# Normalised rows, exponential, gating and mixing of a fused attention and expert layer moved to other engines and other places in the slot

### What is the reference?

```python
h = tok(x, W, b, cls_token, pos_embedding, gamma, beta)       # patches @ W + b, + pos, layernorm, * gamma + beta
h = concatenate([h, txt], axis=1)                             # [32, 69, 256]
# attention on n = layernorm(h)
scores = einsum('bqhd,bkhd->bhqk', n @ Wq, n @ Wk) * 0.125 + position_bias
h = h + einsum('bhqk,bkhd->bqhd', softmax(scores), n @ Wv).reshape(B, S, 1024) @ Wo
# experts on n = layernorm(h)
topv, topi = top_k(n @ gate_w, 2); w = softmax(topv)
s = silu(einsum('bnd,edr->bner', n, Wu)) * einsum('bnd,edr->bner', n, Wv)
h = h + (the two kept experts' s @ Wo, weighted by w)
```

### What does the change do?

Rows of both layernorms leave POOL. At the head of slot 2 ACT does two tiles of the experts' rows (as scale and bias) and DVE the third; at the head of slot 4 ACT does the patch rows and DVE the text rows. ACT's exponential stands right behind K's copy in every slot but slot 5, ahead of the copy of the transposed probabilities. DVE does the gating product (`u`) of slots 3 and 4 ahead of the softmax sum. In slot 6 two of the four mixing products (`mix`) stand ahead of the transposed probabilities instead of one. In the prologue the low parts of the first weight pieces are on DVE instead of POOL, the class rows are done in three parts, and loads and fillers are reordered; in the tail the expert weights' transpose, the gating exponential and the low parts move forward, and short fillers are added on PE. The diff, cut to its core:

```diff
-        0: ([("yback", k - 1, 0), ("yback", k - 1, 1)] + qk + [("wob", k, 0)], [("wob", k, 1)] + v),
+        0: (qk[:1] + [("yback", k - 1, 0), ("yback", k - 1, 1)] + qk[1:] + [("wob", k, 0)], [("wob", k, 1)] + v),
         1: (qk + [("aback", k, 0), ("aback", k, 1)], tok + v),
         2: (qk, v + [("xb", k, 0), ("xb", k, 1)]),
         3: (qk + [("logit", k, 0), ("u", k, 0), ("v", k, 0)], [("u", k, 1), ("v", k, 1)] + v),
         4: (qk + [("u", k, 2), ("v", k, 2)], [("u", k, 3), ("v", k, 3)] + v),
         5: (v + xf + [("woa", a, 0)] + qk, [("woa", a, 1)]),
-        6: (qk[:1] + [("wT", k, 0)] + qk[1:] + [("mix", k, 0)],
-            [("mix", k, 1)] + v[:1] + [("mix", k, 2)] + v[1:] + [("mix", k, 3)]),
+        6: (qk[:1] + [("wT", k, 0)] + qk[1:] + [("mix", k, 0), ("mix", k, 1)],
+            v[:1] + [("mix", k, 2)] + v[1:] + [("mix", k, 3)]),
...
-    ("v", 1), ("u", 2), ("v", 2), ("u", 3), ("v", 3), ("wT", 0), ("mix", 0), ("mix", 1), ("mix", 2), ("mix", 3))]
+    ("v", 1), ("u", 2), ("v", 2), ("wT", 0), ("u", 3), ("v", 3), ("mix", 0), ("mix", 1), ("mix", 2), ("mix", 3))]
...
-        lo_at = {(-1, 6): [3, 4], (-1, 7): [5], **later}
+        lo_at = {(-1, 6): [3], (-1, 7): [4], (0, 0): [5, 6], **{k: v for k, v in later.items() if k != (0, 0)}}
...
-        def split(i):
-
-            return (piece_split_pool, i + 1) if i < 2 else (piece_split, i - 1)
+        def reuses(i):
+
+            return i - STAGES if i > STAGES + 3 else i - STAGES - 1
 
         def staged(i):
             shape = pieces[i][1].shape
-            buffer = act_f[:].rearrange("p t c -> p (t c)") if i % STAGES == 2 else stage[:, i % STAGES, :]
+            if i == STAGES:
+                buffer = xt[1][:].rearrange("p k n -> p (k n)")
+            else:
+                place = i if i < STAGES else (i - 1) % STAGES
+                buffer = act_f[:].rearrange("p t c -> p (t c)") if place == 2 else stage[:, place, :]
...
+            sp.dma_start(pos_of[0], posx[0:P, :]).then_inc(pos_loaded[0], 16)
             sp.dma_start(xt[1][:], xp[1]).then_inc(x_loaded[1], 16)
+            sp.dma_start(pos_of[1], posx[P % NPATCH:P % NPATCH + P, :]).then_inc(pos_loaded[1], 16)
+            sp.dma_start(onehot_sb, onehot).then_inc(table_consts, 16)
+            sp.dma_start(table_sb, table).then_inc(table_consts, 16)
...
-                    pe.wait_ge(ln_out["front"], g + 1)
-                    if g == 0:
-                        pe.wait_ge(first_rows_dve, 1)
-                        pe.wait_ge(first_rows_act, 1)
+                    pe.wait_ge(ln_out["front"], 2 * g + 2)
...
-                    pe.wait_ge(ln_out["back"], g + 1)
+                    pe.wait_ge(ln_out["back"], 2 * g + 2)
...
+            def rows_back(g, tiles):
+                act.wait_ge(ln_shift["back"], g + 1)
+                w = ln["back"]
+                for t in tiles:
+                    last = act.activation(xn[:, t, :], h_res[g % 2][:, t, :], ACT.Identity,
+                                          bias=w["nm"][0:RT, t:t + 1], scale=w["rs"][0:RT, t:t + 1])
+                return last
+
+            def rows_front(g, t):
+                act.wait_ge(ln_shift["front"], g + 1)
+                w = ln["front"]
+                act.activation(xn_tok[t % 2][:], tokx[t % 2][:], ACT.Identity, bias=w["nm"][:, t % 2:t % 2 + 1],
+                               scale=w["rs"][:, t % 2:t % 2 + 1]).then_inc(ln_out["front"], 1)
...
-            act.wait_ge(first_shift, 1)
-            act.activation(xn_tok[1][:], tokx[1][:], ACT.Identity, bias=first_shift_of[:], scale=ln["front"]["rs"][:, 1:2])\
-               .then_inc(first_rows_act, 1)
+            rows_front(0, 1)
...
+                    if back and n == 2:
+                        rows_back(b - 1, (0, 1)).then_inc(ln_out["back"], 1)
+                    if front and n == 4:
+                        rows_front(b + 1, b + 2)
                     if alive(m):
                         act.wait_ge(ctx_done, m + 1)
                         act.copy(ctxT[0][:, m % PAIRS, :], psC[:, 0, 0:COLS]).then_inc(ctx_hi, 1)
                     waiting = alive(m + 2)
                     for j in first:
                         dense(*j)
-                        if waiting and (j[0], j[2]) in (("wob", 0), ("u", 0), ("u", 2), ("xf", 1)):
+                        if waiting and (j[0] == "k" or (j[0], j[2]) == ("xf", 1)):
                             exp(m + 2)
                             waiting = False
+                    if waiting:
+                        exp(m + 2)
+                    if back and n == 7:
+                        high_part(b - 1, 2)
+                        high_part(b - 1, 3)
                     if alive(m + 1):
                         act.wait_ge(probsT_done, m + 2)
                         at_least(act, ctx_done, m + 1)
                         act.copy(PT[:], psT[0:S, :, 0:COLS]).then_inc(probsT_ready, 1)
-                    if waiting:
-                        exp(m + 2)
                     if back and n == 4:
-                        act.wait_ge(top_less, b)
-                        act.activation(gate[:], gate[:], ACT.Exp).then_inc(logit_exp, 1)
+                        gate_exp(b - 1)
...
+            def shift_of(kind, g):
+                w, n = ln[kind], P if kind == "front" else RT
+                dve.wait_ge(ln_rstd[kind], g + 1)
+                dve.scalar_tensor_tensor(w["nm"][0:n, :], w["mv"][0:n, :, 0], -1.0, w["rs"][0:n, :],
+                                         ALU.mult, ALU.mult).then_inc(ln_shift[kind], 1)
+
+            def rows_back(g, t):
+                w = ln["back"]
+                return dve.tensor_scalar(xn[:, t, :], h_res[g % 2][:, t, :], w["mv"][0:RT, t, 0:1], w["rs"][0:RT, t:t + 1],
+                                         ALU.subtract, ALU.mult)
+
+            def rows_text():
+                w = ln["front"]
+                dve.tensor_scalar(xn_text[:], text[:], w["mv"][:, 2, 0:1], w["rs"][:, 2:3],
+                                  ALU.subtract, ALU.mult).then_inc(ln_out["front"], 1)
...
-            piece(2)
-            dve.wait_ge(ln_rstd["front"], 1)
-            dve.scalar_tensor_tensor(first_shift_of[:], w["mv"][:, 1, 0:1], -1.0, w["rs"][:, 1:2],
-                                     ALU.mult, ALU.mult).then_inc(first_shift, 1)
-            dve.tensor_scalar(xn_tok[0][:], tokx[0][:], w["mv"][:, 0, 0:1], w["rs"][:, 0:1],
-                              ALU.subtract, ALU.mult).then_inc(first_rows_dve, 1)
+            piece(0)
+            shift_of("front", 0)
+            dve.tensor_scalar(xn_tok[0][:], tokx[0][:], w["mv"][:, 0, 0:1], w["rs"][:, 0:1], ALU.subtract, ALU.mult)
+            rows_text()
...
+            piece(1)
+            piece(2)
...
+                    before_sum = first + [j for j in second if j[0] == "u"]
+                    behind_sum = [j for j in second if j[0] != "u"]
+                    if back and n == 2:
+                        shift_of("back", b - 1)
+                        rows_back(b - 1, 2).then_inc(ln_out["back"], 1)
+                    if front and n == 4:
+                        shift_of("front", b + 1)
+                        rows_text()
...
-                    for j in first:
+                        tok_stats(tile)
+                    for j in before_sum[:len(first)]:
...
+                    for j in before_sum[len(first):]:
+                        dense(*j)
+                    for i in lo_at.get((b, n), ()):
+                        piece(i)
                     if alive(m + 2):
                         dve.wait_ge(exp_done, m + 3)
                         dve.tensor_reduce(sm[m % 2][:], prob[m % 2][:], AX.X, ALU.add).then_inc(sum_ready, 1)
...
-                        front_stats(b + 1, tiles)
-                    for j in second:
+                        front_stats(b + 1, (tile,))
+                    for j in behind_sum:
...
-            def normalise_back(g):
-                w = ln["back"]
-                pool.wait_ge(ln_rstd["back"], g + 1)
-                for t in range(TILES):
-                    last = pool.tensor_scalar(xn[:, t, :], h_res[g % 2][:, t, :], w["mv"][0:RT, t, 0:1],
-                                              w["rs"][0:RT, t:t + 1], ALU.subtract, ALU.mult)
-                last.then_inc(ln_out["back"], 1)
-
-            def normalise_front(g, tiles):
-                w = ln["front"]
-                pool.wait_ge(ln_rstd["front"], g + 1)
-                for t in tiles:
-                    pool.tensor_scalar(xn_tok[t % 2][:], tokx[t % 2][:], w["mv"][:, t % 2, 0:1], w["rs"][:, t % 2:t % 2 + 1],
-                                       ALU.subtract, ALU.mult)
-                pool.tensor_scalar(xn_text[:], text[:], w["mv"][:, 2, 0:1], w["rs"][:, 2:3],
-                                   ALU.subtract, ALU.mult).then_inc(ln_out["front"], 1)
...
-            def piece(i):
-                pool.wait_ge(piece_hi, i + 1)
```

(97 more changed lines are left out.)

74 lines of the change are left out of this document (37 added, 37 removed).

### What did one profiled run look like?

The page is one execution under the profiler, slowest core; times in us unless marked ns, Lnnn a source line. Parts: engine busy times, 40 slices in busy tenths (PEclk is TensorE's granted clock), DMA queues, the critical chain, the costliest instruction groups (busy, mean ns, idle before and its releaser), DMA issues.

```text
span 623.7 us, 13812 instructions
## 1 busy us (share of the span) xinstructions
PE 560.3 (90%) x5478; PEld 516.8 (83%) x5478; DVE 322.4 (52%) x781; ACT 285.9 (46%) x679; POOL 270.1 (43%) x277
## 2 busy tenths in 40 slices
PE   8498889899998999989998999989998999979985
PEld 6387788789898879889898988979797998969884
DVE  2646656755355543565345553655446543536344
ACT  2146556545434544446433554445444454435322
POOL 3533634653425633544426534346426534344212
PEclk8779889989798988989798897989799997979788
DMA  7353121100011000200011000200010000100000
GB/s 242 52 177 115 44 62 60 35 19 1 1 47 43 11 1 11 69 12 10 1 46 43 11 2 1 79 9 11 2 29 21 6 2 1 38 1 1 2 19 18
DMA packets 15217, 21.12 MB, mean 34 GB/s; under 512 B 2432, under 2 KB 11538, under 8 KB 15122
## 3 DMA queue, kind: packets, MB, share of 16 engines
q1 hardware_dynamic: 14238, 19.36, 10.7%
q10 hardware_dynamic: 916, 0.88, 0.6%
HBM read 16.16 MB, written 5.13 MB: 34 GB/s over the span
## 4 chain that ended last, share of the span: by engine, by line
PE 64%; DVE 12%; POOL 9%; issue 6%; ACT 5%; DMA 1%; DVEq 1%; ACTq 1%; POOLq 0%
PE psD L417 15%; PE psD L418 12%; PE psD L419 12%; PE psS L529 6%; PE psC L551 5%; POOL xn L1123 4%; PE psT L539 4%; PE psD L461 2%; DVE sm L1092 2%; POOL prob L1201 2%; ACT prob L704 2%; DMA pos_rows<-posx 1%; DVE prob L1064 1%; DVE mx L1069 1%; ACT V L674 1%
## 5 line engine op out<-in xcount | busy, mean ns | idle before, releaser
L1214 POOL TENSOR_TENSOR prob<-prob,rc 69x552 f32<-69x552 f32 x64 | 72.3, 1130 | 179.6 <-DVE rc L1094 179.6
L417 PE MATMUL psD<-XT_hi,Wqkv_hi 128*128 128x276 f32 x384 | 134.5, 350 | 16.4 <-DVE act_f L843 8.2
L418 PE MATMUL psD<-XT_lo,Wqkv_hi 128*128 128x276 f32 x384 | 121.3, 316 | 0.0
L419 PE MATMUL psD<-XT_hi,Wqkv_lo 128*128 128x276 f32 x384 | 121.1, 315 | 0.0
L1201 POOL TENSOR_TENSOR prob<-prob,mx 69x552 f32<-69x552 f32 x64 | 70.9, 1108 | 111.6 <-DVE mx L1069 111.6
L417 PEld LDWEIGHTS psD<-XT_hi,Wqkv_hi 128*128 128x128 f32 x384 | 81.2, 211 | 25.6 <-DVE act_f L843 9.4
L418 PEld LDWEIGHTS psD<-XT_lo,Wqkv_hi 128*128 128x128 f32 x384 | 82.4, 215 | 0.0
L419 PEld LDWEIGHTS psD<-XT_hi,Wqkv_lo 128*128 128x128 f32 x384 | 82.2, 214 | 0.0
L1092 DVE TENSOR_REDUCE sm<-prob 69x8 f32<-69x552 f32 x64 | 46.1, 720 | 61.5 <-ACT prob L704 61.4
L1064 DVE TENSOR_TENSOR prob<-psS,bias 69x552 f32<-69x552 f32 x64 | 46.5, 726 | 58.9 <-PE psS L529 58.9
L551 PE MATMUL psC<-PT,V 69*64 69x69 f32 x1024 | 49.9, 244 | 9.0 <-ACT V L674 8.9
(11 more groups left out here) (209 smaller groups left out, 1211.2 us busy)
## 6 DMA issues: line engine op xcount, KB each, us to landing
xt<-xp SPq DMA_DIRECT2D x9, 384.0 KB, 3.1
stage<-wqkv SPq DMA_DIRECT2D x6, 384.0 KB, 4.7
out<-act_f SPq DMA_DIRECT2D x7, 276.0 KB
h_res<-h SPq DMA_DIRECT2D x4, 276.0 KB
xt<-h SPq DMA_DIRECT2D x4, 276.0 KB
text<-txt SPq DMA_DIRECT2D x8, 128.0 KB, 2.1
h<-txt SPq DMA_DIRECT2D x8, 128.0 KB
pos_rows<-posx SPq DMA_DIRECT2D x7, 128.0 KB, 2.4
```

What stands on the lines that cost most here:

```text
L417: pe.matmul(out_ap, w[0], x[0], start=first, stop=False)
L418: pe.matmul(out_ap, w[0], x[1], start=False, stop=False)
L419: return pe.matmul(out_ap, w[1], x[0], start=False, stop=last)
L1214: pool.tensor_tensor(pr[:], pr[:], rc[m % 2][:].unsqueeze(2).to_broadcast((S, 2 * GB, S)), ALU.mult).then_inc(probs_ready, 1)
```

### What were the times without the change?

| what | before |
|---|---|
| time, median of 3 | 626.78 us |
| profiled execution, its own time | 625.87 us |
| its span | 623.7 us |
| PE busy | 560.3 us (90%) |
| PE weight loads busy | 516.8 us (83%) |
| DVE busy | 322.4 us (52%) |
| ACT busy | 285.9 us (46%) |
| POOL busy | 270.1 us (43%) |
| granted TensorE clock, mean | 0.909 |

### Faster or slower?

Change in run time: -6.2%.

The changed kernel took 588.04 us (median of four runs, 586.41 to 592.07), the kernel before beside it 627.52 us. The ratio is 0.938, 95% interval 0.933 to 0.943: faster by 6.2%. The profiled execution's span fell from 623.7 to 584.7 us, by 39.0 us.

The account below looks back on a forecast made before the run. TensorE, busy 90% of the span, was taken as the bound, with gains only from waits and half-clock stretches: seven bodies at 5.4 us, plus prologue 3 and tail 1, less 6, gave 36 us, so 591 us (572 to 612).

Parts of the forecast that it names:

- The chain: Slot 2: tiles on POOL delay softmax, exponential and V's copy; moving them returns 2.3 us per body.
- The step: Slot 6: two mixing products ahead of the sum and an earlier exponential remove the 1.4 us wait; 2.7 us per body.
- lost clock per body: Half-speed stretches in each body: about 0.9 us lost after slot 2's wait, 3.5 us after slot 6's.
- The gating term: Slots 3 and 4: gating behind the softmax sum costs 0.8 us per body; 0.4 us counted as gain.
- The new waits at the slots' heads: Slots 2 and 4: ACT and DVE wait for POOL's reciprocal root; 6 us deducted in all.
- the forecast's case of a slower kernel: Slot-head waits delay bank copies 2 us per body and lower the clock in two new places: about 640 us; chance 0.05.
- The start: Prologue: the 7.7 us wait shrinks by about 3 us without weight splitting on POOL.
- The tail: End of the kernel: the tail gives 1 us.

### Why was the prediction right?

The forecast was 591 us (572 to 612), and 588.04 us was measured. The sign and the mechanism in the loop were right; that the total was so close is luck, since two wrong terms cancelled: the loop gave more than forecast, and the start lost time where a gain was forecast.

**Main cause.** The kernel became faster because GpSimd no longer normalises rows between its softmax steps. With the loop's rows alone put back on GpSimd the kernel took 614.95 us, 27 us more than the changed kernel; with everything in the loop put back it took 617.41 us, and with only the rows moved then 589.11 us, 28 us less. The chain is the one forecast: three tiles held GpSimd for 3.85 us, the softmax subtraction stood behind them, then the exponential, then the copy of V whose PSUM bank the next transpose needed. In the kernel before, behind the tiles that began at 188.50 us:

```profile
192.32 1.10 POOL L1201 TENSOR_TENSOR prob<-prob,mx 69x552 f32<-69x552 f32 x1
...
193.46 0.66 ACT L704 ACTIVATE prob<-prob 69x552 f32<-69x552 f32 x1 [1.75 <-POOL prob L1201]
...
194.03 0.56 ACT L674 COPY V<-psD 69x512 f32<-69x512 f32 x1
...
194.65 0.46 PE L446 MATMUL psD<-ident,xn 92*128 92x92 f32 x3 [1.72 <-ACT V L674]
```

This wait, 10.3 us in six bodies before, is 0.8 us after; in the last body, behind them, it is still 1.6 us. With the loop's rows alone put back it is 9.0 us, but there TensorE's wait for the gating product grew as well, from 5.4 to 12.6 us: in one body GpSimd's rows of slot 4 made the exponential late, which now stands ahead of ScalarE's tanh for gating, and TensorE waited 2.0 us. That way was not in the forecast, and no run took the rows of slot 2 and of slot 4 apart.

**Slot 6.** The step said that two mixing products ahead of the sum, with the exponential earlier, remove the wait of 1.4 us. It is gone, but either edit does it: with one mixing product put back the kernel took 593.09 us, with the exponential put back 585.27 us, and the wait is 1.0 us in six bodies with the first and absent with the second; with both at their old places (gating and the weights' low parts too) it is back, 8.2 us in six bodies. Together with gating these edits are worth 18.3 us (589.11 us with the rows alone, 570.78 us with all but the weights' low parts changed).

**The clock was mis-sized.** The forecast counted 4.4 us of lost clock per body, took back about 2 us of it, and gave each body 5.4 us less nearly 1 us for new waits. A body gained 7.7 us: from 71.5 to 63.8 us. Over six bodies TensorE was idle for 19.0 us less, and the same matmuls were busy for 27.1 us less (4.5 us per body), since the granted clock went from 0.92 to 1.00. It did not come back in part: from 132.2 to 514.9 us it never fell. Slot 2's loss had also been read too low: the forecast's window ended at 198 us with 0.9 us lost, but the clock was still 0.61 from 198 to 200 us, and the whole stretch lost 1.7 us. The Trainium skill (TensorE: Matmul & The Clock Gate, Terms) puts the penalty of throttled time at that time multiplied by one minus the clock's ratio; as an estimate by that page, 0.92 over 428.8 us gives 34.3 us. The trace shows 27.1 us as busy time, so the Trainium skill's figure is an upper bound here. Added up over stretches of 2 us, where the rounding of 0.92 plays no part, the loss is 32.5 us. Matmuls of 276 columns follow each other every 0.13 us at the upper level and every 0.23 us at the lower, a little less than twice, which goes the same way.

**The gating term gave nothing.** 0.4 us per body was counted for gating ahead of the sum. TensorE waited 4.8 us for that product in the six bodies before and 5.4 us after.

**The new waits at the slots' heads cost little in the loop.** 6 us were deducted for them, and the forecast's case of a slower kernel rested on them. They are there: in six bodies VectorE waits 8.1 us for GpSimd's root and ScalarE 16.4 us for VectorE's shift. TensorE's wait for the copy of Q, which stands behind ScalarE's rows, is 1.8 us in all six bodies. In the start the moved rows may cost more: with the rest of the loop at its old order, the first experts' transpose came at 118.2 us with the rows moved and at 115.4 us without; what makes these 2.8 us stays open.

**The start had the wrong sign.** A gain of 3 us was forecast. The first patch transposes do come earlier, at 21.5 instead of 27.6 us. But the first transpose of the experts' rows, in the next body, came at 132.2 instead of 121.2 us, 11.0 us later. The step that failed is that the diff's move of the weights' low parts ahead of the softmax sum was not priced at all. VectorE works in order; it waited up to 5.0 us for ScalarE's high part, which stayed at the end of the slot, and the finished exponential waited with it. VectorE's waits for the high parts in the loading bodies, in the changed kernel:

```profile
DVE Wup_lo L816 <- ACT Wup_hi L660: 15.9, 4, 5.0
DVE Wo_lo L816 <- ACT Wo_hi L660: 8.4, 3, 3.6
...
DVE Wqkv_lo L816 <- ACT Wqkv_hi L660: 7.3, 2, 3.7
DVE Wdown_lo L816 <- ACT Wdown_hi L660: 5.0, 1, 5.0
```

That is 36.6 us. With only the low parts put back behind the sum these waits are 10.4 us, the transpose comes at 118.7 us, and the kernel takes 570.78 us, 17 us less than the change as it was made. At 118.7 us the start would have gained 2.5 us, about the 3 us forecast.

**The tail.** 1 us was forecast; from the seventh experts' transpose to the end the change gained 3.9 us (73.7 to 69.8 us). With the whole loop at its old engines and order, so with only prologue, tail and the order of slot 0 changed, the end took 72.9 us, 0.8 us less than before, and the kernel 617.41 us against 628.63 us beside it (one run each). So the tail's own edits gave about what was forecast. With the loop's rows moved as well the end took 66.8 us, and with everything changed 69.8 us; what cost these 3.0 us stays open.

### What carries over to other kernels?

Read what an engine off the critical path delays, not how busy it is: GpSimd was busy 43% of the span, and 3.85 us of its work at the wrong place cost a wait on TensorE and a stretch at half clock in every body. Before moving an instruction forward on an engine that works in order, look at who makes its input and when: one that comes late holds everything behind it, here a softmax sum for up to 5 us. When a wait brings the clock down, count the whole slow stretch with the wait, and check the start and end of a kernel apart from its loop.

### What did the runs show of the hardware that was not expected?

The clock's price was larger than the waits'. In the kernel before, the 1.4 us wait of slot 6 was followed in all six bodies by matmuls at the lower level (1.2 GHz, 0.50): in one body the clock was 0.57, 0.50, 0.50 and 0.72 in four stretches of 2 us from 230 us, 3.4 us lost for the 1.4 us waited. In the changed loop a wait of 0.9 us in each body was followed by no fall, and the clock stayed at 1.00 for 382.7 us. The same wait does not always have the same price: with the rows alone moved, the wait of slot 6 came six times at 1.36 us, and after it the clock lost between 1.7 and 5.1 us in five bodies and nothing in one.

A row operation costs the three engines very different times. One tile of the experts' rows (92x256) took 1.30 us on GpSimd before, and 0.40 us on VectorE and 0.59 us on ScalarE after.

VectorE and GpSimd hold each other up. In the prologue before, a row product on VectorE took 2.04 us beside GpSimd's weight splitting; without that neighbour it takes 0.48 us. The kernel before:

```profile
17.24 1.84 POOL L1167 TENSOR_TENSOR Wqkv_lo<-stage,Wqkv_hi 128x768 fp32r<-128x768 f32 x1
17.32 2.04 DVE L892 SCALAR_TENSOR_TENSOR tokx<-tokx,rs_tok,affine 128x256 f32<-128x256 f32 x1 [0.47 <-POOL rs_tok L1172]
```

The changed kernel:

```profile
14.40 0.48 DVE L915 SCALAR_TENSOR_TENSOR tokx<-tokx,rs_tok,affine 128x256 f32<-128x256 f32 x1
```

The Trainium skill (GPSIMD Engine Reference, Key points) says that GpSimd shares its SBUF interfaces with VectorE and contends with VectorE's instructions that have two SBUF inputs. VectorE's instruction here is of that kind, and the trace agrees: 2.04 against 0.48 us, a factor of four.

The delay can fall on GpSimd instead. In the changed kernel its subtraction took 2.11 us beside VectorE's weight splitting, against 1.11 us at 258.82 us, while VectorE's instruction took 0.95 us, as long as the one at 50.77 us without that neighbour (0.96 us):

```profile
45.93 2.11 POOL L1225 TENSOR_TENSOR prob<-prob,mx 69x552 f32<-69x552 f32 x1 [0.64 <-DVE mx L1120]
46.12 0.95 DVE L816 TENSOR_TENSOR Wqkv_lo<-stage,Wqkv_hi 128x768 fp32r<-128x768 f32 x1
```
